# A pre-norm FFN–attention–FFN block: an issue moved behind a wait, and queues written in another order

## The chip, the cores and the metric

The kernel runs on the 8 cores of one Trainium2 chip. Each core computes one of 8 batch entries by itself, with all weights; no core talks to another. The metric is the device time of the slowest core in microseconds (us). A core has TensorE (PE in the rows; PEld is its weight load), VectorE (DVE), ScalarE (ACT), GpSimd (POOL) and SyncE (SP), each with its own queue of instructions taken in order, and 16 DMA engines.

## The reference, cut to what matters

Per batch entry, x is 256 rows of 256 numbers, float32.

```python
x = x + 0.5 * ffn(layernorm(x))
x = x + attn(layernorm(x))
x = x + 0.5 * ffn(layernorm(x))

def ffn(x):            # base product and a gated low-rank part, 64 rows of A in 32 pairs
    g = repeat(sigmoid(x @ router_W.T), 2) + biases
    top_v, top_i = top_k(g, 8)
    gating = scatter(top_v, top_i) / sum(top_v) * 8
    return x @ base_W.T + 2.0 * ((x @ A.T) * gating @ B.T)

def attn(x):           # 16 heads, latent queries (192) and latent keys/values (64)
    q = rmsnorm(x @ w_qa.T, g_qa) @ w_qb.T          # per head: 128 plain, 64 rotary
    ckv, k_pe = split(x @ w_kva.T)
    k, v = split(rmsnorm(ckv, g_kva) @ w_kvb.T)     # per head: 128 keys, 128 values
    q_pe, k_pe = rotary(q_pe), rotary(k_pe)         # k_pe is shared by all heads
    p = softmax(causal([q, q_pe] @ [k, k_pe].T / sqrt(192)))
    return concat_heads(p @ v) @ w_o.T
```

## The kernel before, in words

The 256 rows are two tiles of 128 rows, t = 0 and t = 1. Everything stays in on-chip memory. The queue of each engine is written out by hand: `ORDER` (lines 63 to 111) holds, for each of four engines, a list of words `stage.t.i`, and each engine's block walks its list and issues the instructions of each stage (for TensorE lines 983 to 1023). Between engines only semaphores order the work. So a stage that waits holds up everything behind it in its engine's list.

The stages, in the order of the data:

- *First FFN* (suffix f): `norm_f` takes mean and variance on VectorE (L551, L555), `shift_f` subtracts the mean (L529), GpSimd makes the reciprocal root (L331 to L337). `turn_x_f` transposes x on TensorE (L766), ScalarE copies it out (L400). `route_f` (L788) gives the gate's and A's products, `base_f` (L799) the base product. `gate_f.t.0` to `.6` is the top-8 gating on VectorE (L562 to L590); step 2 adds the biases (L569) and waits for the load of `gains`. `turn_h_f` transposes the gated low-rank part h, ScalarE copies it (L393), `lora_f` multiplies it (L809), and `add_f` makes x1 (L597).
- *Weights for attention*: `gains` makes gdiag on VectorE (L536, L537), a product on TensorE (L771) and a copy on ScalarE. `center` sums the FFN weights on TensorE (L779) and makes the centred weights of the second FFN on VectorE (L544). `absorb.part.c` multiplies the plain query weights with the key weights, 4 heads at a time (L857); ScalarE rounds the product to a high part (L423), VectorE makes the low part (L651). `rotary_w.0.c` rounds the rotary query weights: the high part on ScalarE (L429), the low part on GpSimd (L353). `wvo` multiplies value and output weights (L872).
- *Latents*: `norm_q`, `shift_q` (L526, writes q_shifted), `turn_x_q`, `qkv` (L829), `raw` (L604), `squares`, `rms`, `latents` (transposes; ScalarE L412 the high part, VectorE L624, L627 the low part), `key_rotary`, `keys`, `keys_low`.
- *Queries*: `chunk.t.c` gives 4 heads (5 matmuls, L891); ScalarE copies them out (L442), `rotate` is shared by VectorE (L670, L671) and GpSimd (L360, L364), `turn_q` transposes.
- *Attention*: in groups of 4 heads (t = 0) or 2 (t = 1): `scores` (L921; VectorE takes the row's extreme, L682), `exps` (ScalarE, L459), `invert`, `scale_p` (VectorE), `turn_p` (transposes, ScalarE copies them to probT, L468), `values` (L952), `o` (high and low part), `project.t.i` (L967, L970), `add_p` makes x2 (L710).
- *Second FFN* (suffix b): as the first, without `shift`; `add_b`, and the store.

`fill` and `keep` are matmuls on constants whose result nobody reads; `keep` waits for all probabilities to be copied.

Loads are issued by SP in one list (lines 294 to 308), without waits; only `gains` and the lora weights are issued by ScalarE (lines 479 and 480), ahead of its list of stages. What is needed early comes first: x, the identity, the routing and base weights, then `qb_nope[:, 0:4]` and `wk_raw` (for `absorb.*.0`), `rotary_raw[:, :, 0:4]` (for `rotary_w.0.0`), and `qkv_wt`.

Of the kernel before, what the change touches and what calls it, by code (L numbers as in the profile page):

```python
# [64 lines left out]
        fill.0.8 fill.0.18 fill.0.0 fill.0.20 fill.0.10 fill.0.11 fill.0.7 fill.0.12 fill.0.3 turn_x_f.0.0  # L65
        turn_x_f.1.0 route_f.0.0 route_f.1.0 fill.0.1 fill.0.17 base_f.0.0 base_f.1.0 turn_h_f.0.0 gains.0.0
        fill.0.16 lora_f.0.0 turn_h_f.1.0 absorb.0.0 absorb.1.0 lora_f.1.0 turn_x_q.0.0 center.0.0 qkv.0.0
        turn_x_q.1.0 fill.0.13 latents.0.0 qkv.1.0 chunk.0.0 latents.1.0 absorb.0.1 absorb.1.1 chunk.1.0
        keys.0.0 absorb.0.2 absorb.1.2 absorb.0.3 turn_q.0.0 chunk.0.1 absorb.1.3 turn_q.1.0 chunk.0.2 keys.1.0
        scores.0.0 chunk.0.3 turn_q.0.1 wvo.0.0 scores.0.1 turn_q.0.2 chunk.1.1 turn_q.0.3 scores.0.2 chunk.1.2  # L70
        turn_p.0.0 scores.0.3 chunk.1.3 turn_p.0.1 scores.1.0 turn_q.1.1 scores.1.1 wvo.0.1 values.0.0
        values.0.1 wvo.0.2 turn_p.0.2 scores.1.2 turn_q.1.2 scores.1.3 turn_p.0.3 values.0.2 wvo.0.3 values.0.3
        turn_p.1.0 scores.1.4 turn_q.1.3 scores.1.5 turn_p.1.1 project.0.0 turn_p.1.2 project.0.1 turn_p.1.3
        values.1.0 values.1.1 values.1.2 scores.1.6 turn_p.1.4 scores.1.7 turn_x_b.0.0 turn_p.1.5 values.1.3
        values.1.4 values.1.5 turn_p.1.6 project.1.0 turn_p.1.7 route_b.0.0 values.1.6 values.1.7 project.1.1
        project.1.2 project.1.3 turn_h_b.0.0 turn_x_b.1.0 route_b.1.0 keep.0.2 base_b.0.0 keep.0.0 lora_b.0.0
        base_b.1.0 turn_h_b.1.0 lora_b.1.0
    """,
    "scalar": """
        turn_x_f.0.0 turn_x_f.1.0 gate_f.0.0 gate_f.1.0 turn_h_f.0.0 gains.0.0 turn_h_f.1.0 rotary_w.0.0  # L80
        absorb.0.0 turn_x_q.0.0 rotary_w.0.1 turn_x_q.1.0 squares.0.0 latents.0.0 squares.1.0 latents.1.0
        chunk.0.0 absorb.0.1 chunk.1.0 rotary_w.0.2 rotary_w.0.3 keys.0.0 absorb.0.2 turn_q.0.0 chunk.0.1
        absorb.0.3 turn_q.1.0 chunk.0.2 chunk.0.3 turn_q.0.1 exps.0.0 turn_q.0.2 keys.1.0 chunk.1.1 turn_q.0.3
        exps.0.1 chunk.1.2 turn_p.0.0 exps.0.2 wvo.0.0 chunk.1.3 turn_p.0.1 exps.0.3 turn_q.1.1 wvo.0.1 o.0.0
        exps.1.0 wvo.0.2 turn_p.0.2 turn_q.1.2 exps.1.1 turn_p.0.3 exps.1.2 o.0.1 turn_p.1.0 wvo.0.3 exps.1.3
        turn_p.1.1 turn_q.1.3 exps.1.4 turn_p.1.2 exps.1.5 turn_p.1.3 turn_p.1.4 exps.1.6 turn_p.1.5 o.1.0
        exps.1.7 turn_x_b.0.0 turn_p.1.6 o.1.1 turn_p.1.7 gate_b.0.0 o.1.2 o.1.3 turn_x_b.1.0 gate_b.1.0
        turn_h_b.0.0 turn_h_b.1.0
    """,
    "vector": """  # L90
        norm_f.0.0 norm_f.1.0 norm_f.0.1 shift_f.0.0 norm_f.1.1 shift_f.1.0 gate_f.0.0 gate_f.0.1 gate_f.1.0
        gate_f.0.2 gains.0.0 gate_f.0.3 gate_f.0.4 gate_f.0.5 gate_f.1.1 gate_f.0.6 gate_f.1.2 gate_f.1.3
        gate_f.1.4 gate_f.1.5 gate_f.1.6 add_f.0.0 norm_q.0.0 norm_q.0.1 shift_q.0.0 add_f.1.0 norm_q.1.0
        norm_q.1.1 shift_q.1.0 absorb.0.0 raw.0.0 latents.0.0 key_rotary.0.0 raw.1.0 keys.0.0 key_rotary.1.0
        latents.1.0 center.0.0 rotate.0.0 keys.1.0 absorb.0.1 rotate.1.0 absorb.0.2 absorb.0.3 turn_q.1.0
        rotate.0.1 scores.0.0 keys_low.0.0 rotate.0.2 rotate.0.3 scores.0.1 invert.0.0 scale_p.0.0 scores.0.2
        rotate.1.1 invert.0.1 scale_p.0.1 keys_low.1.0 scores.0.3 rotate.1.2 wvo.0.0 rotate.1.3 scores.1.0
        invert.0.2 scale_p.0.2 invert.0.3 turn_q.1.1 scores.1.1 scale_p.0.3 o.0.0 wvo.0.1 invert.1.0 scores.1.2
        scale_p.1.0 turn_q.1.2 scores.1.3 invert.1.1 wvo.0.2 scale_p.1.1 invert.1.2 wvo.0.3 scale_p.1.2
        invert.1.3 scores.1.4 scale_p.1.3 o.0.1 turn_q.1.3 invert.1.4 scores.1.5 add_p.0.0 norm_b.0.0 invert.1.5  # L100
        scale_p.1.4 scale_p.1.5 scores.1.6 norm_b.0.1 scores.1.7 invert.1.6 scale_p.1.6 o.1.0 invert.1.7
        scale_p.1.7 o.1.1 gate_b.0.0 gate_b.0.1 o.1.2 gate_b.0.2 gate_b.0.3 o.1.3 gate_b.0.4 gate_b.0.5
        gate_b.0.6 add_p.1.0 norm_b.1.0 norm_b.1.1 gate_b.1.0 gate_b.1.1 gate_b.1.2 gate_b.1.3 gate_b.1.4
        gate_b.1.5 gate_b.1.6 add_b.0.0 add_b.1.0
    """,
    "gpsimd": """
        norm_f.0.0 norm_f.1.0 rotary_w.0.0 norm_q.0.0 rotary_w.0.1 norm_q.1.0 rms.0.0 rms.1.0 rotate.0.0
        rotate.1.0 rotary_w.0.2 rotary_w.0.3 rotate.0.1 rotate.0.2 rotate.0.3 rotate.1.1 rotate.1.2 rotate.1.3
        norm_b.0.0 norm_b.1.0
    """,  # L110
}


def stages(engine):

# [973 lines left out]
```

## Time and profile before

| | |
|---|---|
| median of 3 runs | 80.56 us (79.8 to 81.03) |
| the profiled execution | 80.08 us |
| its span, slowest core (the eight: 77.5 to 78.3) | 78.3 us |
| granted TensorE clock, mean per core | 0.991 to 1.000 |
| busy: TensorE, VectorE, ScalarE, GpSimd | 70.9, 54.9, 46.6, 25.8 us |
| DMA | 7.56 MB, nearly all of it in the first 28 us |

The rows of the trace are of the slowest core, in microseconds from the first instruction (its span). A timeline row is: start, duration, engine, line, operation, output<-input, shapes, how many instructions are merged, and in brackets the idle time before the first of them with what ended it ("issue": nothing that the profile shows). Instructions of an engine overlap a little: the next one starts before the one before has ended.

### The profile page before, as it was taken

What the parts mean: (1) busy time and instruction counts of PE and PEld (TensorE: products, weight loads), DVE (VectorE), ACT (ScalarE), POOL (GpSimd) and SP (SyncE); (2) the same over time, 40 slices, a digit from 0 to 9 for tenths busy, and PEclk for the clock granted to TensorE, in tenths of its full rate; (3) what the DMA queues carried; (4) which work ended last, traced back from release to release, by engine and by line L of the source; (5) the groups of instructions that cost most, each with busy time, mean ns of one, the idle gap of its engine ahead of it and who ended that gap; (6) DMA issues with size and microseconds to landing.
All of it is one profiled execution on the core that took longest, in us unless ns stands there. A gap on an engine that the chain in (4) does not pass through costs nothing.

```text
span 78.3 us, 1858 instructions; the slowest of 8 cores (77.5 to 78.3 us)
## 1 busy us (share of the span) xinstructions
PE 70.9 (91%) x610; PEld 59.4 (76%) x610; DVE 54.9 (70%) x229; ACT 46.6 (60%) x140; POOL 25.8 (33%) x52
## 2 busy tenths in 40 slices
PE   4999989699999799999999999999999999969830
PEld 4998857465769588788899779799999899939510
DVE  0250989954899327776698999989979775873720
ACT  6104136315659873587999999998952996312000
POOL 5063003787268993780384700000000500013000
PEclk9999999999999999999999999999999999999999
DMA  1979999999996200000000000000000000000011
GB/s 26 221 162 202 314 385 389 393 220 313 398 312 243 88 15 0 13 0 0 0 4 8 0 0 0 4 0 0 0 8 0 0 0 0 8 0 0 0 67 67
DMA packets 3321, 7.56 MB, mean 96 GB/s; under 512 B 560, under 2 KB 1904, under 8 KB 3184
## 3 DMA queue, kind: packets, MB, share of 16 engines
q1 hardware_dynamic: 3088, 7.31, 29.4%
q10 hardware_dynamic: 224, 0.13, 0.9%
q8 instruction: 5, 0.08, 0.5%
q14 instruction: 4, 0.03, 0.2%
HBM read 7.18 MB, written 0.26 MB: 95 GB/s over the span
## 4 chain that ended last, share of the span: by engine, by line
PE 69%; DVE 12%; DMA 6%; issue 4%; ACT 4%; SPq 1%; DVEq 0%
PE bank L766 15%; PE bank L921 12%; PE bank L891 11%; PE bank L952 6%; DMA fw<-in_ffn_w 6%; PE bank L872 5%; PE bank L967 4%; PE bank L857 3%; PE bank L788 2%; PE bank L799 2%; PE bank L809 2%; PE bank L970 2%; DVE q_shifted L526 2%; PE bank L779 2%; PE bank L829 1%
## 5 line engine op out<-in xcount | busy, mean ns | idle before, releaser
L459 ACT ACTIVATE qb_nope<-qb_nope,low 128x128 f32<-128x128 f32 (+1 forms) x32 | 14.3, 458 | 0.9 <-DVE low L682 0.9
L682 DVE CUSTOM_DVE_ANT_0 qb_nope<-bank,consts 128x128 f32<-128x128 f32 (+1 forms) x32 | 9.8, 351 | 2.6 <-issue 2.6
L697 DVE TENSOR_TENSOR qb_nope<-qb_nope,inv 128x512 f32<-128x512 f32 x12 | 8.6, 724 | 0.2
L468 ACT COPY probT<-bank 128x512 f32<-128x512 f32 x12 | 7.0, 584 | 2.5 <-PE bank L766 2.5
L331 POOL TENSOR_SCALAR b_var<-b_mv 128x1 f32<-128x1 f32 x2 | 0.4, 219 | 24.3 <-DVE b_mv L555 24.3
L442 ACT ACTIVATE qnat<-bank,rms 128x512 f32<-128x512 f32 x8 | 5.5, 688 | 3.9 <-PE bank L891 3.9
L364 POOL TENSOR_TENSOR qnat<-qr 128x256 f32<-128x256 f32 x8 | 5.9, 732 | 5.7 <-DVE qr L671 5.7
L766 PE MATMUL bank<-consts,qb_nope 128*128 128x128 f32 x48 | 7.4, 276 | 0.0
L353 POOL TENSOR_TENSOR wq_lo<-rotary_raw,wq_hi 128x512 fp32r<-128x512 f32 x4 | 5.0, 1272 | 6.8 <-ACT wq_hi L429 6.8
L360 POOL TENSOR_TENSOR qr<-qnat,consts 128x256 f32<-128x256 f32 x8 | 6.4, 795 | 2.6 <-ACT qnat L442 2.2
L891 PE MATMUL bank<-wq_hi,qlT 128*128 128x512 f32 x16 | 7.0, 438 | 0.1
L975 PE MATMUL bank<-warm_src 128*128 128x128 f32 x26 | 5.6, 384 | 1.1 <-POOL rms_eps L319 1.1
L952 PE MATMUL bank<-probT,kc 128*64 128x128 f32 x96 | 6.5, 277 | 0.0
L459 ACT ACTIVATION_READ_ACCUMULATOR qb_nope<-qb_nope,low 128x1 f32 x32 | 6.4, 200 | 0.0
L891 PE MATMUL bank<-wq_lo,qlT 128*128 128x512 f32 x16 | 6.3, 395 | 0.0
L766 PEld LDWEIGHTS bank<-consts,qb_nope 128*128 128x128 f32 x48 | 5.4, 141 | 1.0 <-issue 0.7
L952 PEld LDWEIGHTS bank<-probT,kc 128*64 128x64 f32 x96 | 5.3, 137 | 0.9 <-issue 0.5
L975 PEld LDWEIGHTS bank<-warm_src 128*128 128x128 f32 x26 | 5.1, 288 | 1.1 <-POOL rms_eps L319 1.0
L857 PEld LDWEIGHTS bank<-wk_raw,qb_nope 128*64 128x64 f32 x128 | 4.2, 138 | 1.5 <-issue 1.3
L921 PE MATMUL bank<-keyT_hi,qT_hi 128*128 128x256 f32 x16 | 5.2, 324 | 0.0
L857 PE MATMUL bank<-wk_raw,qb_nope 128*64 128x64 f32 x128 | 4.6, 225 | 0.6 <-issue 0.6
L766 PE MATMUL bank<-consts,qnat 128*128 128x128 f32 x32 | 4.9, 276 | 0.0
(150 smaller groups left out, 179.9 us busy)
## 6 DMA issues: line engine op xcount, KB each, us to landing
wo_t<-in_wo_t SPq DMA_DIRECT2D x1, 2048.0 KB, 18.9
qb_nope<-in_qb_nope SPq DMA_DIRECT2D x2, 384.0 KB, 7.0
qb_nope<-in_qb_nope SPq DMA_DIRECT2D x1, 768.0 KB, 10.1
wk_raw<-in_wk SPq DMA_DIRECT2D x1, 512.0 KB, 7.3
rotary_raw<-in_rotary SPq DMA_DIRECT2D x2, 256.0 KB, 7.6
rotary_raw<-in_rotary SPq DMA_DIRECT2D x1, 512.0 KB, 12.0
wv_raw<-in_wv SPq DMA_DIRECT2D x1, 512.0 KB, 19.3
qkv_wt<-in_qkv_w SPq DMA_DIRECT2D x1, 320.0 KB, 7.8
```

The lines of the kernel that those rows point to most:

```text
L360: nc.gpsimd.tensor_tensor(qr1[:, n % 2], qnat[:, n % QBUF, :, KL:KD], cos_t[:, t, :].unsqueeze(1).broadcast_to([P, HG, DR]), ALU.mult).the ...
L364: nc.gpsimd.tensor_tensor(qnat[:, n % QBUF, :, KL:KD], qr1[:, n % 2], qr2[:, n % 2], ALU.add).then_inc(rot_ready, 1)
L459: last = nc.scalar.activation(prob[:, n % BUF, part], neg[:, n % BUF, part], ACT.Exp, scale=-1.0, bias=low[:, t, h:h + 1], accum_out=den[: ...
L468: nc.scalar.copy(probT[:, n % BUF, :], probT_ps[:]).then_inc(probT_ready, 1)
L682: last = nc.vector.tensor_tensor_reduce(neg[:, n % BUF, part], score_ps[n % 2][:, part], mask[:, S - width:S], 1.0, BIG, ALU.add, ALU.min, ...
L697: nc.vector.tensor_tensor(by_head, by_head, inv[:, t, heads].unsqueeze(2).broadcast_to([P, GROUP[t], width]), ALU.mult).then_inc(prob_read ...
L766: return nc.tensor.transpose(dst, src, ident)
L857: last = mm(bank[two * QT:(two + 1) * QT, at:at + KL], qb_nope[:, h, rows], wk_raw[:, h, :], start=True, stop=True)
L891: last = mm(chunk_ps[:], q, w[:, part, heads, :].rearrange("p h c -> p (h c)"), start=(k == 0), stop=(k == len(parts) - 1))
L921: last = mm(score_ps[n % 2][:, j * width:(j + 1) * width], q[:, h, :], key[:, 0:width], start=(k == 0), stop=(k == len(parts) - 1))
L952: last = mm(o_ps[t][part][two * KL:(two + 1) * KL, pair * P:(pair + 1) * P], kc[:, k, 0:KL], probT[:, n % BUF, j * width + k * P:j * width ...
L975: mm(score_ps[1][:, 0:P], warm_src[:], warm_src[:], start=True, stop=True)
```

## The change

Three things. ScalarE waits for x to have landed before it issues the loads of `gains` (biases and gains) and of the lora weights. Of SP's loads, the first part of `qb_nope` goes behind `wk_raw` and the first part of `rotary_raw`. And all four lists of `ORDER` are written anew; among the moves: on GpSimd both first rotary roundings go behind `norm_q` of both tiles, and `rotary_w.0.2` goes between the rotations of the two tiles; on VectorE `gains` goes from the middle of the first gate to the end of the second, and `center` from behind `latents.1.0` to the front of it; on TensorE `center` goes from between `turn_x_q.0.0` and `qkv.0.0` to behind `latents.0.0`, `absorb.*.0` behind `lora_f.1.0`, and near the end `project.1.0` to behind `turn_p.1.7`. No stage's instructions change. The number of `fill` stages falls from 13 to 11, that of `keep` rises from 2 to 4.

```diff
 ORDER = {
     "tensor": """
-        fill.0.8 fill.0.18 fill.0.0 fill.0.20 fill.0.10 fill.0.11 fill.0.7 fill.0.12 fill.0.3 turn_x_f.0.0
-        turn_x_f.1.0 route_f.0.0 route_f.1.0 fill.0.1 fill.0.17 base_f.0.0 base_f.1.0 turn_h_f.0.0 gains.0.0
-        fill.0.16 lora_f.0.0 turn_h_f.1.0 absorb.0.0 absorb.1.0 lora_f.1.0 turn_x_q.0.0 center.0.0 qkv.0.0
-        turn_x_q.1.0 fill.0.13 latents.0.0 qkv.1.0 chunk.0.0 latents.1.0 absorb.0.1 absorb.1.1 chunk.1.0
-        keys.0.0 absorb.0.2 absorb.1.2 absorb.0.3 turn_q.0.0 chunk.0.1 absorb.1.3 turn_q.1.0 chunk.0.2 keys.1.0
-        scores.0.0 chunk.0.3 turn_q.0.1 wvo.0.0 scores.0.1 turn_q.0.2 chunk.1.1 turn_q.0.3 scores.0.2 chunk.1.2
-        turn_p.0.0 scores.0.3 chunk.1.3 turn_p.0.1 scores.1.0 turn_q.1.1 scores.1.1 wvo.0.1 values.0.0
...
-        values.1.0 values.1.1 values.1.2 scores.1.6 turn_p.1.4 scores.1.7 turn_x_b.0.0 turn_p.1.5 values.1.3
-        values.1.4 values.1.5 turn_p.1.6 project.1.0 turn_p.1.7 route_b.0.0 values.1.6 values.1.7 project.1.1
-        project.1.2 project.1.3 turn_h_b.0.0 turn_x_b.1.0 route_b.1.0 keep.0.2 base_b.0.0 keep.0.0 lora_b.0.0
-        base_b.1.0 turn_h_b.1.0 lora_b.1.0
+        fill.0.9 fill.0.10 fill.0.15 fill.0.12 fill.0.20 fill.0.13 fill.0.6 fill.0.4 fill.0.5 turn_x_f.0.0
+        fill.0.0 turn_x_f.1.0 route_f.0.0 route_f.1.0 base_f.0.0 base_f.1.0 turn_h_f.0.0 lora_f.0.0 turn_h_f.1.0
+        fill.0.14 lora_f.1.0 absorb.0.0 absorb.1.0 turn_x_q.0.0 gains.0.0 turn_x_q.1.0 qkv.0.0 qkv.1.0
+        latents.0.0 center.0.0 latents.1.0 chunk.0.0 absorb.0.1 absorb.1.1 chunk.1.0 keys.0.0 absorb.0.2
+        absorb.1.2 chunk.0.1 turn_q.0.0 keys.1.0 absorb.0.3 absorb.1.3 chunk.0.2 turn_q.1.0 scores.0.0 chunk.0.3
+        turn_q.0.1 wvo.0.0 wvo.0.1 turn_q.0.2 chunk.1.1 scores.0.1 turn_q.0.3 scores.0.2 chunk.1.2 turn_p.0.0
+        scores.0.3 scores.1.0 chunk.1.3 turn_q.1.1 scores.1.1 turn_p.0.1 values.0.0 wvo.0.2 values.0.1
...
+        turn_p.1.3 values.1.1 values.1.2 turn_p.1.4 turn_x_b.0.0 scores.1.7 turn_p.1.5 values.1.3 route_b.0.0
+        turn_p.1.6 values.1.4 values.1.5 values.1.6 turn_p.1.7 project.1.0 values.1.7 project.1.1 project.1.2
+        project.1.3 keep.0.1 turn_x_b.1.0 route_b.1.0 keep.0.3 turn_h_b.0.0 base_b.0.0 base_b.1.0 lora_b.0.0
+        turn_h_b.1.0 keep.0.5 keep.0.4 lora_b.1.0
     """,
     "scalar": """
-        turn_x_f.0.0 turn_x_f.1.0 gate_f.0.0 gate_f.1.0 turn_h_f.0.0 gains.0.0 turn_h_f.1.0 rotary_w.0.0
-        absorb.0.0 turn_x_q.0.0 rotary_w.0.1 turn_x_q.1.0 squares.0.0 latents.0.0 squares.1.0 latents.1.0
...
-        exps.0.1 chunk.1.2 turn_p.0.0 exps.0.2 wvo.0.0 chunk.1.3 turn_p.0.1 exps.0.3 turn_q.1.1 wvo.0.1 o.0.0
...
+        turn_x_f.0.0 turn_x_f.1.0 gate_f.0.0 gate_f.1.0 turn_h_f.0.0 turn_h_f.1.0 rotary_w.0.0 turn_x_q.0.0
+        gains.0.0 absorb.0.0 turn_x_q.1.0 rotary_w.0.1 latents.0.0 squares.0.0 latents.1.0 squares.1.0 chunk.0.0
...
+        exps.0.1 chunk.1.2 turn_p.0.0 exps.0.2 exps.0.3 turn_q.1.1 wvo.0.1 turn_p.0.1 chunk.1.3 exps.1.0 o.0.0
...
     """,
     "vector": """
-        norm_f.0.0 norm_f.1.0 norm_f.0.1 shift_f.0.0 norm_f.1.1 shift_f.1.0 gate_f.0.0 gate_f.0.1 gate_f.1.0
-        gate_f.0.2 gains.0.0 gate_f.0.3 gate_f.0.4 gate_f.0.5 gate_f.1.1 gate_f.0.6 gate_f.1.2 gate_f.1.3
-        gate_f.1.4 gate_f.1.5 gate_f.1.6 add_f.0.0 norm_q.0.0 norm_q.0.1 shift_q.0.0 add_f.1.0 norm_q.1.0
-        norm_q.1.1 shift_q.1.0 absorb.0.0 raw.0.0 latents.0.0 key_rotary.0.0 raw.1.0 keys.0.0 key_rotary.1.0
-        latents.1.0 center.0.0 rotate.0.0 keys.1.0 absorb.0.1 rotate.1.0 absorb.0.2 absorb.0.3 turn_q.1.0
...
-        scale_p.1.7 o.1.1 gate_b.0.0 gate_b.0.1 o.1.2 gate_b.0.2 gate_b.0.3 o.1.3 gate_b.0.4 gate_b.0.5
-        gate_b.0.6 add_p.1.0 norm_b.1.0 norm_b.1.1 gate_b.1.0 gate_b.1.1 gate_b.1.2 gate_b.1.3 gate_b.1.4
...
+        norm_f.0.0 norm_f.1.0 norm_f.0.1 shift_f.0.0 norm_f.1.1 shift_f.1.0 gate_f.0.0 gate_f.0.1 gate_f.0.2
+        gate_f.1.0 gate_f.0.3 gate_f.1.1 gate_f.0.4 gate_f.0.5 gate_f.1.2 gate_f.0.6 gate_f.1.3 gate_f.1.4
+        gate_f.1.5 gains.0.0 gate_f.1.6 add_f.0.0 norm_q.0.0 norm_q.0.1 shift_q.0.0 add_f.1.0 norm_q.1.0
+        norm_q.1.1 shift_q.1.0 absorb.0.0 raw.0.0 raw.1.0 latents.0.0 key_rotary.0.0 center.0.0 latents.1.0
+        key_rotary.1.0 keys.0.0 rotate.0.0 keys.1.0 absorb.0.1 rotate.1.0 absorb.0.2 keys_low.0.0 absorb.0.3
...
+        norm_b.0.1 o.1.2 gate_b.0.0 o.1.3 gate_b.0.1 gate_b.0.2 add_p.1.0 norm_b.1.0 gate_b.0.3 norm_b.1.1
+        gate_b.0.4 gate_b.0.5 gate_b.0.6 gate_b.1.0 gate_b.1.1 gate_b.1.2 gate_b.1.3 gate_b.1.4 gate_b.1.5
...
     """,
     "gpsimd": """
-        norm_f.0.0 norm_f.1.0 rotary_w.0.0 norm_q.0.0 rotary_w.0.1 norm_q.1.0 rms.0.0 rms.1.0 rotate.0.0
-        rotate.1.0 rotary_w.0.2 rotary_w.0.3 rotate.0.1 rotate.0.2 rotate.0.3 rotate.1.1 rotate.1.2 rotate.1.3
+        norm_f.0.0 norm_f.1.0 norm_q.0.0 norm_q.1.0 rotary_w.0.0 rotary_w.0.1 rms.0.0 rms.1.0 rotate.0.0
+        rotary_w.0.2 rotate.1.0 rotary_w.0.3 rotate.0.1 rotate.0.2 rotate.0.3 rotate.1.1 rotate.1.2 rotate.1.3
         norm_b.0.0 norm_b.1.0
     """,
 }
...
             load(fw[:, :, RA:FW], ffn_w[:, :, RA:FW], base_w_loaded)
-            load(qb_nope[:, 0:4], qb_nope_in[:, 0:4], qb_nope_loaded[0])
             load(wk_raw[:], wk, wk_loaded)
             load(rotary_raw[:, :, 0:4], rotary_in[:, :, 0:4], rotary_loaded[0])
+            load(qb_nope[:, 0:4], qb_nope_in[:, 0:4], qb_nope_loaded[0])
             load(qkv_wt[:], qkv_w, qkv_w_loaded)
...
             nc.scalar.activation(table_warm[:], nhalf[:], ACT.Exp)
+            act.wait_ge(x_loaded, 16)
             act.dma_start(gains[:], gains_in).then_inc(gains_loaded, 16)
             act.dma_start(lora_t[0:R, :], lora_b).then_inc(lora_loaded, 16)
```

## Rows read from the trace of the kernel before

**Rows 1.** Busy time by stretch: length, engines with counts, PEclk, DMA share, GB/s.

```profile
35.00:45.00 10.00, 10.00 (x80) 8.77 (x79) 8.40 (x45) 9.34 (x34) 4.90 (x7) 1.00 0.01 2
45.00:58.00 13.00, 13.00 (x128) 11.68 (x124) 12.62 (x47) 11.78 (x34) 0.00 (x0) 1.00 0.01 2
```

**Rows 2.** Timeline of the first microseconds: an SP issue, transposes, copy, routing.

```profile
4.10 0.55 SPq L292 DMA_DIRECT2D rotary_raw<-in_rotary  x1
...
5.05 1.06 PE L766 MATMUL bank<-consts,f_shifted 128*128 128x128 f32 x4
...
5.72 0.80 ACT L400 COPY f_xT<-bank 128x256 f32<-128x256 f32 x2 [3.50 <-PE bank L766]
...
6.25 1.40 PEld L788 LDWEIGHTS bank<-fw,f_xT 128*128 128x128 f32 x8 [0.54 <-DMA fw<-in_ffn_w]
```

**Rows 3.** DMA issues: what, queue, count, KB each, median us from issue to landing.

```profile
rotary_raw<-in_rotary SPq DMA_DIRECT2D x2, 256.0 KB, 7.6
...
gains<-in_gains ACTq DMA_DIRECT2D x1, 65.0 KB, 2.6
...
lora_t<-in_lora_b ACTq DMA_DIRECT2D x1, 64.0 KB, 4.1
```

**Rows 4.** Timeline of VectorE: bias addition, the gdiag products, add of x1.

```profile
8.33 0.23 DVE L569 TENSOR_TENSOR f_val<-f_sig,gains 128x64 f32<-128x64 f32 x1
...
8.47 0.28 DVE L536 TENSOR_SCALAR gdiag<-consts,gains 128x128 f32<-128x128 f32 x1
8.67 0.28 DVE L537 TENSOR_SCALAR gdiag<-consts,gains 128x128 f32<-128x128 f32 x1
...
11.75 0.48 DVE L597 SCALAR_TENSOR_TENSOR x<-bank,f_half_rstd,x_sb 128x256 f32<-128x256 f32 x1 [0.17 <-PE bank L809]
```

**Rows 5.** Timeline: a GpSimd rounding, both q_shifted, VectorE's step of center.

```profile
12.92 1.27 POOL L353 TENSOR_TENSOR wq_lo<-rotary_raw,wq_hi 128x512 fp32r<-128x512 f32 x1 [6.16 <-ACT wq_hi L429]
12.95 1.39 DVE L526 TENSOR_SCALAR q_shifted<-x,q_mv 128x256 f32<-128x256 f32 x1
...
15.44 0.35 DVE L526 TENSOR_SCALAR q_shifted<-x,q_mv 128x256 f32<-128x256 f32 x1
...
22.09 0.89 DVE L544 SCALAR_TENSOR_TENSOR fw_b<-bank,fw 128x704 f32<-128x704 f32 x1
```

**Rows 6.** Timeline from absorb to chunk 1.0, TensorE and ScalarE.

```profile
11.95 1.15 PE L857 MATMUL bank<-wk_raw,qb_nope 128*64 128x64 f32 x32
12.06 0.28 ACT L393 ACTIVATE f_hT<-bank 128x128 f32<-128x128 f32 x1 [0.64 <-PE bank L766]
...
13.15 0.59 ACT L423 CAST wq_hi<-bank 128x512 fp32r<-128x512 f32 x1 [0.31 <-PE bank L857]
...
14.73 1.35 PE L779 MATMUL bank<-fw,warm_src 128*128 128x352 f32 x4
...
14.93 0.37 ACT L400 COPY q_xT<-bank 128x256 f32<-128x256 f32 x1 [1.19 <-PE bank L766]
...
15.91 1.24 PE L829 MATMUL bank<-qkv_wt,q_xT 128*128 128x320 f32 x4
...
22.11 0.19 PEld L891 LDWEIGHTS bank<-wq_hi,qlT 128*128 128x128 f32 x1 [0.24 <-DVE qlT L627]
```

**Rows 7.** The chain of waits near the end: one full projection, start and us.

```profile
64.07 0.95 PE bank L967 x8
65.02 0.48 PE bank L970 x4
```

**Rows 8.** Timeline near the end: last transposes, routing, values, residual add.

```profile
65.34 0.60 PE L766 MATMUL bank<-consts,qb_nope 128*128 128x128 f32 x4
...
65.77 0.58 PE L788 MATMUL bank<-fw_b,b_xT 128*128 128x96 f32 x4
...
66.29 1.09 PE L952 MATMUL bank<-probT,kc 128*64 128x128 f32 x16
...
69.04 0.42 DVE L710 TENSOR_TENSOR x<-bank,x 128x256 f32<-128x256 f32 x1
```

## The prediction before the result

> **What bounds the kernel now.** I read the busy time by stretches first. From 35 to 58 us TensorE is busy without a break, VectorE for 84 to 97% and ScalarE for 91 to 93%, at a granted clock of 1.00, the level of 2.4 GHz [rows 1]. So the middle is a pipeline bound by work: a new order can't shorten it much, it can only let it begin and end earlier. The timeline and the chain of waits then show three places outside it.
>
> First, the start. TensorE turns x at 5.05 us, and the first routing product waits 0.54 us for its weights, until 6.25; the copy that feeds it began at 5.72 and takes 0.4 (two in 0.80), so it could start at about 6.1 [rows 2].
>
> Second, the way from the first FFN to the latents. VectorE's gating runs one short instruction after another, and two gdiag products stand in the middle of it [rows 4]. The subtraction of the mean from x1 (q_shifted) took 1.39 us for tile 0 and 0.35 for tile 1, at the same shape; the long one began 0.03 us after GpSimd had started a rotary rounding of 1.27 us, and ended 0.15 after it [rows 5]. Then center, four matmuls, stands between the transposes of x1 and the projection qkv of tile 0, and chunk 1.0 starts at 22.11, after a wait for the low half of the latents of tile 1 [rows 6].
>
> Third, the end: from the last projection of a full part at 64.07 [rows 7] to the residual add of tile 1 at 69.04 [rows 8]. Everything behind that add is one chain of short steps.
>
> **The start, part by part.** The gains and lora loads leave the front of the DMA engines; they are issued when x has landed, at about 3.45 instead of 1.0. This helps the routing weights, but a routing product before 6.1 has no operand: at most 0.15 gained. Against it, the new order puts a warm-up matmul pair between the two transposes of x. The four matmuls there take 1.06, some 0.21 each [rows 2], so tile 1's move 0.43 back and the first routing product, behind them, starts at about 6.35: 0.1 later than before. Bounds: 0.15 gained to 0.3 lost; I take 0.1 lost, as TensorE takes its queue in order and those rows are the nearest. Two warm-up stages less between routing and base change nothing, as base has time until the gate is done. The two issues cost ScalarE nothing: it waits for the first transposes until 5.72 [rows 2].
>
> The gains are first used by the bias addition at 8.33 [rows 4]. Their load took 2.6 us, the lora load 4.1 [rows 3]: 3.45 plus either is 6.05 or 7.55, both in time, and lora is used after 11. Of the SP loads, wk and the first rotary part (768 KB) now come ahead of the first qb_nope part, which takes the place that the first rotary part had: issued at 4.10 [rows 2], landed 7.6 later [rows 3], 11.7. Its user absorb started at 11.95 [rows 6] and now stands behind lora of tile 1, at 12.75. That hides it, with 1 us of cover; without it absorb and all behind it is late one for one.
>
> **The gate.** The gdiag products (0.20 from one to the next, 0.4 together) move behind most of the gating of tile 1, but a bias addition and a reciprocal of tile 1 fill part of the gap. I take 0.2 gained for tile 0 (bounds 0 and 0.4). With the 0.1 lost above, the add of x1 comes at 11.65 instead of 11.75 [rows 4].
>
> **The stall of q_shifted.** Both rotary roundings go behind norm_q of both tiles on GpSimd, so at 12.85 only its short instructions run there and q_shifted takes 0.35: it ends at 13.2 instead of 14.34, 1.14 earlier. lora of tile 1 now stands ahead of absorb; the copy that it needs was there at 12.34 [rows 6], so it runs at 12.3 instead of after absorb's end at 13.1, and the second q_shifted ends at 14.7 instead of 15.79. What is late next is TensorE: lora to 12.75, absorb's 32 matmuls 1.15 to 13.9, and only then the transposes of x1. ScalarE copies them at 14.35 instead of 14.93 [rows 6]: about half of the 1.14 is passed on. ScalarE then copies the gains, the absorbed weights (0.59) and x1 of tile 1 (0.37), to 16.1. qkv of tile 0, now behind the transposes of tile 1, runs from 15.2, that of tile 1 from 16.2 to 17.4 (1.24 for four matmuls).
>
> Latents 0 are turned at 17.4. center (1.35 with its end, 1.2 to the next start) follows and hides their copy (0.37) and rounding (two VectorE steps of 0.28, as in rows 4). Latents 1 at 18.9, chunk 0.0 to 20.2, two absorb stages 1.1 to 21.3. VectorE meanwhile: key rotary of tile 0 to 19.5, center's 0.89 [rows 5] to 20.4, latents 1 to 21.0. The roundings on GpSimd run from 15.5 to 18.1; what is behind them there is due at 18.9. So chunk 1.0 starts at 21.3 instead of 22.11: 0.8 gained, with TensorE the later of two near limits. Bounds: 0.3, if center's VectorE step, now ahead of latents 1, pushes them half a microsecond further; 1.2, if the whole stall comes through.
>
> **The middle.** TensorE's work is as before, but for the warm-up stages in front. The order carries wvo.0.1 into the wait for the first probabilities and pulls scores.1.0 ahead. Following each queue with the durations of before, I find TensorE waiting nowhere for more than a tenth, but with margins of 0.3 to 0.5 at scores.1.3 and values.0.1, where ScalarE now runs exps.0.2 and exps.0.3 back to back. I take 0.35 gained; bounds 0.9 gained and 0.8 lost (all that the head gave).
>
> Here the rows on q_shifted [rows 5] bear against the change too: the roundings don't go away, rotary_w.0.2 now runs between two rotations on GpSimd. If it blocks the rotation products of tile 1 on VectorE as q_shifted was blocked, that is at most one rounding, 1.27. Behind those products stands the rounding of absorb 2, which waits for a copy about 1.1 later, so I cost it at 0.15 inside the 0.35, and keep 1.27 as the bound.
>
> The Trainium skill, SBUF — State Buffer, section Who interferes with whom, has such a rule: a Vector instruction with two SBUF inputs is blocked for the whole of a GpSimd instruction that reads SBUF, not slowed. [...]
>
> **The end.** From 64.07 to 69.04 are 4.97 us. The work in it: two times 1.43 of projection (0.95 and 0.48 [rows 7]), transposes 0.45 to the next start, routing 0.5, values 0.9 [rows 8], in all 4.7; so 0.3 is idle, where the values wait for ScalarE's copy of the probabilities. The new order puts a whole project.1.0 between the last transposes and the last values, which covers that copy. I take 0.35 gained with a little from the spread of VectorE's work; bounds 0 and 0.5. The gate of tile 0 is now spread around the add; its h has the wait for tile 1's routing, some 2 us, as cover, and without that would be on the path. Two more keep stages run where TensorE waits: nothing.
>
> **Sum.** 0.8 + 0.35 + 0.35 = 1.5 us. The profiled execution took 80.08 us (its span 78.3 and 1.8 around it), so 78.6. The median of before lies 0.48 above that execution: 79.1. Own bounds: 78.0 to 79.9.
>
> **Rivals.** *The gains come late* (slower). Their load now competes with a crowded SP queue. If it takes what an SP load of those microseconds took, 7.6 [rows 3], it lands at 11.05, 2.7 after its use; the gate waits, and the time is 79.1 + 2.7 = 81.8. It begins to cost from a landing at 8.33 on, turns the sign from 9.8 on, and is over 2% slower from 11.4 on. Against it: those SP loads stood behind each other, and both ScalarE loads took 2.6 and 4.1. Chance 0.11, of it 0.07 over 2%.
>
> *The collision moves* with the roundings: a rotation product is blocked and its cover is missing. 1.27 is given back: 80.35. For it rows 5, against it the cover of 1.1. Chance 0.13. [...]
>
> *The middle doesn't pass the head start on*: VectorE (12.62 of 13) or ScalarE (9.34 of 10) [rows 1] binds, at the margins named, and 1.15 is lost. Only the end's 0.35 stays: 80.2. Chance 0.21.
>
> *The forecast*: 0.55, of which 0.42 below 78.95, 2% under the median (2% is about what a measurement of this kernel can tell from no change), as its bounds reach further down than up. Faster 0.42; same 0.13 + 0.13 + 0.21 + 0.04 = 0.51; slower 0.07. The forecast's own range is 78.0 to 79.9; the whole one takes in both rivals of no change: 77.9 to 80.9.
>
> **What would show it.** q_shifted of tile 0 at 0.35, ending near 13.2; chunk 1.0 at 21.3; the add of tile 1 near 67.5, with no wait between the last transposes and the last values. Wrong would be: a wait for DMA ahead of the bias addition; a rotation product or a q_shifted of 1 us; TensorE below 9 tenths between 35 and 58 us; the copy of x1 not before 14.9.

## The result, and the profile after

The changed kernel is slower: the ratio of its time to that of the kernel before is 1.053 (95% interval 1.039 to 1.067). The profiled execution took 84.17 us, with a span of 82.4 us on the slowest core (79.2 to 82.4 over the eight), against 78.3 (77.5 to 78.3) before. The median of its four runs, 87.88 us, is lifted by two of 91 to 93 us in which whole groups of cores showed a lower granted clock (some 0.83); the ratio leaves such runs out. Predicted were 79.1 us, in a range of 77.9 to 80.9.

First the issues of the loads, answering to [rows 3] (columns as there):

```profile
qb_nope<-in_qb_nope SPq DMA_DIRECT2D x2, 384.0 KB, 10.0
...
gains<-in_gains ACTq DMA_DIRECT2D x1, 65.0 KB, 8.5
...
lora_t<-in_lora_b ACTq DMA_DIRECT2D x1, 64.0 KB, 10.3
```

The gains took 8.5 us to land where the sum had 2.6, the lora weights 10.3 where it had 4.1. On the eight cores it was 5.7 to 8.5 and 6.4 to 10.3. The first two parts of qb_nope took 10.0 (median), where the sum had 7.6. The timeline shows the issue and who waits; the bias addition answers to [rows 4], the last three rows to [rows 5], [rows 6] and [rows 8], the routing product to [rows 2]:

```profile
3.72 0.39 ACTq L480 DMA_DIRECT2D gains<-in_gains  x1
...
5.36 1.44 SPq L292 DMA_DIRECT2D rotary_raw<-in_rotary  x1
...
6.29 1.13 PE L789 MATMUL bank<-fw,f_xT 128*128 128x96 f32 x8 [0.28 <-DMA fw<-in_ffn_w]
...
6.84 3.33 SPq L292 DMA_DIRECT2D consts<-in_consts  x1
...
12.34 0.22 DVE L570 TENSOR_TENSOR f_val<-f_sig,gains 128x64 f32<-128x64 f32 x1 [4.43 <-DMA gains<-in_gains]
...
17.41 0.35 DVE L527 TENSOR_SCALAR q_shifted<-x,q_mv 128x256 f32<-128x256 f32 x1
...
26.55 0.19 PEld L892 LDWEIGHTS bank<-wq_hi,qlT 128*128 128x128 f32 x1
...
73.43 0.42 DVE L711 TENSOR_TENSOR x<-bank,x 128x256 f32<-128x256 f32 x1 [0.50 <-PE bank L971]
```

VectorE's bias addition runs at 12.34 instead of 8.33 [rows 4]: 4.0 us late. q_shifted of tile 0 is short, as forecast, but at 17.41. Chunk 1.0 starts at 26.55 instead of 22.11 [rows 6], the add of tile 1 at 73.43 instead of 69.04 [rows 8]. So all of the loss, 4.4 us, is there by chunk 1.0; from chunk 1.0 to that add it is 46.88 us, before 46.93.

On three other cores (0, 5 and 6) the lora weights are late as well: TensorE waits 1.3 to 2.1 us for them, longest on core 5, whose span of 81.9 us is the second longest. Its timeline:

```profile
13.44 1.22 PE L810 MATMUL bank<-lora_t,f_hT 128*128 128x256 f32 x2 [2.12 <-DMA lora_t<-in_lora_b]
```

The packets of the two queues, by stretch, show where the gains were (q1 is SyncE's, q10 ScalarE's; queue, packets, MB, share of 16 engines). From 4 to 8 us only one row stands there:

```profile
q1 hardware_dynamic: 630, 0.87, 96.4%
```

and from 8 to 13 us two:

```profile
q1 hardware_dynamic: 452, 0.74, 73.7%
q10 hardware_dynamic: 212, 0.12, 12.2%
```

ScalarE issued at 3.72, and for 4 us not one packet of its queue moved, while SyncE's issues had grown to 1.44 and 3.33 us each from 0.55. On the other seven cores ScalarE's first packets moved between 6 and 8 us; on core 1 SyncE's issues up to 8 us stayed at 0.55 to 0.7, and the gains took 6.3 us all the same. The second consequence shows in the busy time by stretch (columns as in [rows 1]):

```profile
8.00:10.00 2.00, 1.41 (x7) 0.90 (x5) 0.00 (x0) 0.00 (x0) 0.00 (x0) 1.00 0.74 103
10.00:15.00 5.00, 0.47 (x2) 0.23 (x2) 2.63 (x21) 0.28 (x1) 0.00 (x0) 0.66 0.91 221
15.00:19.00 4.00, 3.97 (x35) 2.77 (x37) 2.62 (x9) 0.79 (x2) 1.10 (x3) 0.57 0.97 327
19.00:22.00 3.00, 3.00 (x24) 2.10 (x21) 1.50 (x7) 2.03 (x5) 2.43 (x5) 1.00 1.10 412
```

TensorE worked 0.47 us of the five behind 10, and its granted clock fell: 0.66 there and 0.57 in the next four, near the lower level of 1.2 GHz, just as its work came back.

### The profile page after: what moved, and what is told of

It is laid out like the page before. It is cut to its first block, busy times and chain, and to the rows that moved or that the text cites. A ratio compares the mean times of both kernels' runs of the same rounds, so it can differ in the third digit from the quotient of the medians.

```text
span 82.4 us, 1858 instructions; the slowest of 8 cores (79.2 to 82.4 us)
## 1 busy us (share of the span) xinstructions
PE 72.1 (88%) x610; PEld 59.6 (72%) x610; DVE 52.4 (64%) x229; ACT 46.9 (57%) x140; POOL 26.2 (32%) x52
## 4 chain that ended last, share of the span: by engine, by line
PE 78%; DMA 14%; DVE 3%; issue 1%; ACT 1%; DVEq 0%
PE bank L767 15%; PE bank L892 12%; PE bank L922 12%; DMA gains<-in_gains 10%; PE bank L953 7%; PE bank L858 5%; PE bank L968 5%; PE bank L873 5%; PE bank L810 4%; DMA x_sb<-in_x 4%; PE bank L830 3%; PE bank L971 2%; PE bank L800 2%; PE bank L789 2%; PE bank L780 1%
## 5 line engine op out<-in xcount | busy, mean ns | idle before, releaser
L698 DVE TENSOR_TENSOR qb_nope<-qb_nope,inv 128x512 f32<-128x512 f32 x12 | 8.1, 685 | 0.1
L976 PE MATMUL bank<-warm_src 128*128 128x128 f32 x22 | 5.1, 406 | 1.1 <-POOL rms_eps L319 1.1
L393 ACT ACTIVATE f_hT<-bank 128x128 f32<-128x128 f32 x2 | 0.6, 278 | 8.4 <-PE bank L767 8.4
L767 PE MATMUL bank<-consts,f_h 128*128 128x128 f32 x2 | 0.9, 434 | 4.7 <-DVE f_h L591 4.7
```

The costliest lines, as they stand in the source:

```text
L698: nc.vector.tensor_tensor(by_head, by_head, inv[:, t, heads].unsqueeze(2).broadcast_to([P, GROUP[t], width]), ALU.mult).then_inc(prob_read ...
L767: return nc.tensor.transpose(dst, src, ident)
L976: mm(score_ps[1][:, 0:P], warm_src[:], warm_src[:], start=True, stop=True)
```

## The experiments

**What the loss is.** Theory: the gains stand behind SyncE's backlog, the gate waits, and the clock falls on top. Rivals: the new queues or the new order of SyncE's loads cost the time; or ScalarE's issue is slow whenever it comes late. First the changed kernel without the wait:

```diff
-            act.wait_ge(x_loaded, 16)
             act.dma_start(gains[:], gains_in).then_inc(gains_loaded, 16)
```

> The changed kernel, with only ScalarE's wait for x taken out again. Theory A (the wait alone makes the loss: the gains land at 9 to 12 us instead of under 4, the gate stands still, and TensorE's clock falls): gains land by 4, the bias addition runs at about 8, no clock below 1.00 on the slowest core, and the time is 78.6 to 79.6, below the kernel before. Rival B (the new queues and load order cost time by themselves): 80.5 or more, even with the gains in time.

Measured: 1.003 (0.997 to 1.008). One line, which holds back both loads, is the whole loss. But the kernel doesn't come out below the one before, as the theory had it; what takes the forecast gain is looked for further down. Then that line alone, in the kernel before:

```diff
+            act.wait_ge(x_loaded, 16)
             act.dma_start(gains[:], gains_in).then_inc(gains_loaded, 16)
```

> The kernel before with only ScalarE's wait for x added. Theory A: the gains land 5.7 to 8.5 us after an issue at 3.5, the first gate waits for them for 1 to 4 us, TensorE's clock falls to 1.2 GHz for some microseconds behind it, and the time is 83 to 86. Rival B: at most 81.5, as in the old order the gains would come in time or the gate be covered.

Measured: 1.048 (1.038 to 1.058); the gains took 5.6 to 9.0 us to land, and the slowest core's timeline has

```profile
11.69 0.23 DVE L570 TENSOR_TENSOR f_val<-f_sig,gains 128x64 f32<-128x64 f32 x1 [3.60 <-DMA gains<-in_gains]
```

Next, the changed kernel with SyncE holding its loads from wk on until the gains are there:

```diff
             load(fw[:, :, RA:FW], ffn_w[:, :, RA:FW], base_w_loaded)
+            sp.wait_ge(gains_loaded, 16)
             load(wk_raw[:], wk, wk_loaded)
```

> The changed kernel with its wait, but SP holds its loads from wk on until the gains have landed. Theory C (the gains are late because SP's loads are already in front of them on the DMA engines): the gains land under 3.5 us after their issue, before 7.3; the loads behind them come about 3 us later, so absorb waits for qb_nope by 1 to 2.5 us: 80 to 82. Rival D (the gains are slow because the late issue itself or the small packets are slow at that hour): 5.5 us or more from issue to landing again, 84 or more.

Measured: 1.049 (1.039 to 1.059), the rival's time (84.5 us, not 80 to 82), but for another reason. The gains now land 3.0 to 3.4 us after their issue, and no gate waits. So the backlog is the cause, not the time of the issue; where in it the load waited no view shows. But everything behind the hold is late (timeline of the slowest core):

```profile
7.70 0.22 DVE L571 TENSOR_TENSOR f_val<-f_sig,gains 128x64 f32<-128x64 f32 x1
...
16.44 1.87 PE L859 MATMUL bank<-wk_raw,qb_nope 128*64 128x64 f32 x30 [4.20 <-DMA qb_nope<-in_qb_nope]
```

Last, the changed kernel with 18 more warm-up stages on TensorE while the gate waits, which parts the two consequences:

```diff
-... base_f.0.0 base_f.1.0 turn_h_f.0.0 ...
+... base_f.0.0 base_f.1.0 fill.0.40 ... fill.0.57 turn_h_f.0.0 ...
```

> The changed kernel with 18 more fill stages (36 matmuls on constants, about 3.9 us at full clock) ahead of the transpose of h, so that TensorE is busy while the gate waits for the gains. Theory A in two parts (the wait costs 1.5 to 4.5 us by its length, and 1 to 3 us more by the lower clock behind it): the gains land as late as before, the granted clock stays 1.00 behind them, and the time is 1 to 2.5 us under the changed kernel, 82 to 83.5. Rival: the clock costs nothing, as later stages have room for it: 84 to 85, as the changed kernel.

Measured: 1.033 (1.025 to 1.041). The gains are as late as ever (bias addition at 12.38 on the slowest core), but the clock stays (busy time by stretch):

```profile
10.00:15.00 5.00, 4.35 (x38) 4.03 (x37) 2.58 (x21) 0.28 (x1) 0.00 (x0) 1.00 0.93 224
15.00:19.00 4.00, 3.77 (x45) 2.57 (x46) 3.15 (x12) 1.31 (x4) 1.71 (x5) 1.00 0.97 280
```

So of the 5.3% some 3.3 are the wait and 2 the clock, about 1.6 us, by the midpoints of intervals that just touch. That is the split of the slowest core, where the added stages are over (13.93) when h is there (13.98). On the other seven cores the gains land earlier, and the added stages hold up the transpose of h by 0.8 to 2.3 us; there the run doesn't part the two.

**What the other parts do.** The new queues alone, with the old loads and no wait (against the kernel before):

```diff
-ORDER = {...as before...}
+ORDER = {...as after...}
```

> The changed kernel without ScalarE's wait and with the load order of before: the four new queues alone. Theory E (the new queues gain 1 to 1.5 us, and the new load order takes it back, because the first part of qb_nope lands at 12.7 to 13.7 and absorb, then the transposes of x1, wait for it): qb_nope lands under 12, absorb waits for no load, chunk 1.0 starts at 20.7 to 21.5 on most cores, and the time is 78.7 to 79.6, below the kernel before. Rival F (the queues gain nothing by themselves, or lose in the middle what the head gains): 80.2 to 80.9, as without the wait.

Measured: 1.000 (0.995 to 1.006), the rival's number. The same with both early loads issued by SyncE behind the base weights:

```diff
             load(fw[:, :, RA:FW], ffn_w[:, :, RA:FW], base_w_loaded)
+            load(gains[:], gains_in, gains_loaded)
+            load(lora_t[0:R, :], lora_b, lora_loaded)
...
-            act.dma_start(gains[:], gains_in).then_inc(gains_loaded, 16)
-            act.dma_start(lora_t[0:R, :], lora_b).then_inc(lora_loaded, 16)
```

> The new queues, the load order of before, and the gains and lora loads issued by SP behind the base weights instead of by ScalarE. Theory C (a load is late by what stands ahead of it on the DMA engines, not by its hour): the gains land by 7.5, in time for the bias addition, and the routing weights land a little earlier than with ScalarE's early issue; 78.5 to 79.6. Rival D (a load of these small packets at that hour is late wherever it stands): the gains land after 8.5 and the gate waits, 80.5 or more.

Measured: 1.002 (0.997 to 1.008), not the expected gain. Routing starts at 5.98 to 6.44 us on the eight cores instead of 6.45 to 7.98 in the run before, so ScalarE's early loads do hold up the routing weights; but four gates wait up to 1.3 us, and on core 4 a rotary rounding waits 4.5. The kernel before with the new order of loads:

```diff
-            load(qb_nope[:, 0:4], qb_nope_in[:, 0:4], qb_nope_loaded[0])
             load(wk_raw[:], wk, wk_loaded)
             load(rotary_raw[:, :, 0:4], rotary_in[:, :, 0:4], rotary_loaded[0])
+            load(qb_nope[:, 0:4], qb_nope_in[:, 0:4], qb_nope_loaded[0])
```

> The kernel before with only the new load order. Theory E: qb_nope lands at 12 to 13.7, the old queue wants it at about 12, ahead of lora of tile 1, so absorb waits up to 1.5 us and lora behind it: 80.8 to 81.8. Rival F: as before, within half a microsecond.

Measured: 1.015 (1.007 to 1.024): in the old queues this part costs. Absorb waits on four cores, worst on the slowest (timeline):

```profile
14.65 1.29 PE L857 MATMUL bank<-wk_raw,qb_nope 128*64 128x64 f32 x32 [2.65 <-DMA qb_nope<-in_qb_nope]
```

The kernel before with GpSimd's roundings moved alone:

```diff
-        norm_f.0.0 norm_f.1.0 rotary_w.0.0 norm_q.0.0 rotary_w.0.1 norm_q.1.0 rms.0.0 rms.1.0 rotate.0.0
+        norm_f.0.0 norm_f.1.0 norm_q.0.0 norm_q.1.0 rotary_w.0.0 rotary_w.0.1 rms.0.0 rms.1.0 rotate.0.0
```

> The kernel before with only GpSimd's list changed: both first rotary roundings behind norm_q of both tiles. Theory G (the 1.39 us of q_shifted was the collision with the rounding): q_shifted takes 0.35 both times, and the transposes of x1 tile 0 start about 1 us earlier; then center and the copy of the absorbed weights are late next, so the time is 79.6 to 80.4, 0.3 to 0.9 below the kernel before. Rival (the long q_shifted had another cause): 1.3 us or more again, and the time as before.

Measured: 1.003 (0.996 to 1.010). q_shifted takes 0.35 on all eight cores, for both tiles, so the rounding was what held it; but no time comes of it, against the expectation. The trace of before, read core by core, suggests why. The 1.39 of [rows 5] is on cores 2, 5 and 6 only; on cores 0 and 3 tile 1's is held instead (1.12 and 0.74), on cores 1, 4 and 7 neither. On core 0 the timeline is:

```profile
12.92 0.35 DVE L526 TENSOR_SCALAR q_shifted<-x,q_mv 128x256 f32<-128x256 f32 x1
...
13.94 0.62 ACT L429 CAST wq_hi<-rotary_raw 128x512 fp32r<-128x512 f32 x1 [1.64 <-DMA rotary_raw<-in_rotary]
14.64 1.27 POOL L353 TENSOR_TENSOR wq_lo<-rotary_raw,wq_hi 128x512 fp32r<-128x512 f32 x1 [7.69 <-ACT wq_hi L429]
...
14.94 1.12 DVE L526 TENSOR_SCALAR q_shifted<-x,q_mv 128x256 f32<-128x256 f32 x1
...
15.43 0.83 PEld L829 LDWEIGHTS bank<-qkv_wt,q_xT 128*128 128x128 f32 x4 [0.90 <-DMA qkv_wt<-in_qkv_w]
```

Its rounding comes later because its load does, and ScalarE and TensorE wait for loads instead. All eight cores end between 77.5 and 78.3 us, the three without a stall at 77.5, 77.7 and 78.2.

**What the queues give when no load is late.** To take the loads out, x is loaded last, behind all weights, and TensorE starts its warm-up behind them too; both kernels have the old load order and no wait on ScalarE.

```diff
-            load(x_sb[:], x, x_loaded)
             load(consts[:, 0:C_MASK], consts_in[:, 0:C_MASK], ident_loaded)
...
             load(wv_raw[:], wv, wv_loaded)
+            sp.wait_ge(wv_loaded, 16)
+            sp.wait_ge(wo_loaded, 16)
+            load(x_sb[:], x, x_loaded)
...
             pe.wait_ge(pool_consts, 3)
+            pe.wait_ge(wv_loaded, 16)
```

> The kernel before with all weights loaded first: x is loaded when the last weights have landed, so no load is late for anything; the time is some 25 to 30 us longer for that, on purpose. Only the distance from the landing of x to the end counts. Theory (the old queues wait for loads in places, and for the rounding on GpSimd): from the first transpose of x to the end 71 to 73 us, some 0.5 to 1.5 less than in the kernel before (73.2). Rival (loads cost the old queues nothing): the same 73.2 +- 0.3.

> As the run with the old queues and x loaded last, but with the new queues (their load order is the old one, and ScalarE has no wait before its loads). Theory (the new queues are shorter by what was predicted, and late loads hide it in the real kernel): 1.0 to 1.7 us shorter than with the old queues. Rival (the new queues are no shorter even when no load is late, so what was predicted of middle and end was wrong): within 0.4 us of it.

Measured, in us from the first VectorE step on x, on the cores where routing comes soonest behind that step (2.35 to 2.36; four of the eight with the old queues, three with the new; rows of cores 7 and 2 below). On the others it takes 2.6 to 2.8, but from chunk 1.0 to the second add all eight agree within 0.04.

| | old queues | new queues | difference |
|---|---|---|---|
| to chunk 1.0 | 17.76 | 16.83 | -0.93 |
| chunk 1.0 to the end of project.0.1 | 34.45 | 34.00 | -0.45 |
| from there to the second add | 11.81 | 12.89 | +1.08 |
| to the end of the span | 72.91 | 72.64 | -0.27 |

By its own expectation the run with the old queues takes 71.5 from the first transpose of x to the end (core 7), 73.2 before (slowest core): late loads cost the old queues some 1.7 us there. The new queues are 0.27 shorter than the old, the rival's number: what the head gains the tail gives back.

One stage, turn_p.1.2 (0.36), stands ahead of the end of project.0.1 in the old order and behind it in the new, so the work of the two stretches differs by -0.09 and +0.72. Timeline of the old queues:

```profile
37.88 1.39 DVE L528 TENSOR_SCALAR q_shifted<-x,q_mv 128x256 f32<-128x256 f32 x1
...
47.05 0.50 PE L893 MATMUL bank<-wq_hi,qlT 128*128 128x512 f32 x1
...
81.50 0.60 PE L768 MATMUL bank<-consts,qb_nope 128*128 128x128 f32 x4
82.03 1.53 PE L954 MATMUL bank<-probT,kc 128*64 128x128 f32 x24
83.49 0.39 PE L923 MATMUL bank<-keyT_hi,qT_hi 128*128 128x256 f32 x1
...
86.23 1.53 PE L954 MATMUL bank<-probT,kc 128*64 128x128 f32 x24
...
89.61 0.60 PE L768 MATMUL bank<-consts,qb_nope 128*128 128x128 f32 x4
90.05 0.58 PE L790 MATMUL bank<-fw_b,b_xT 128*128 128x96 f32 x4
90.56 1.09 PE L954 MATMUL bank<-probT,kc 128*64 128x128 f32 x16
```

and of the new:

```profile
37.55 0.35 DVE L528 TENSOR_SCALAR q_shifted<-x,q_mv 128x256 f32<-128x256 f32 x1
...
45.99 0.50 PE L893 MATMUL bank<-wq_hi,qlT 128*128 128x512 f32 x1
...
79.99 0.60 PE L768 MATMUL bank<-consts,qb_nope 128*128 128x128 f32 x4
80.52 0.66 PE L954 MATMUL bank<-probT,kc 128*64 128x128 f32 x8
...
82.44 1.09 PE L954 MATMUL bank<-probT,kc 128*64 128x128 f32 x16
...
85.45 0.66 PE L954 MATMUL bank<-probT,kc 128*64 128x128 f32 x8
...
87.09 1.53 PE L954 MATMUL bank<-probT,kc 128*64 128x128 f32 x24
...
90.56 0.66 PE L954 MATMUL bank<-probT,kc 128*64 128x128 f32 x8
```

The stall of q_shifted is there on all eight cores with the old queues and on none with the new, and the head gains 0.93. That is the expected mechanism, though the other moves of the head are in the 0.93 too. In the tail TensorE shows no idle row in either, yet takes 0.72 more. The 64 products of values stand in three stretches in the old order and in five in the new. The step from transposes to values takes 0.53 (81.50 to 82.03), that from transposes to routing 0.44 (89.61 to 90.05); from its start to the next row a stretch of 16 products takes 1.02, one of 8 takes 0.59. Added up by kind of work, the new tail spends 0.32 more on transposes (turn_p.1.2 taken off), 0.31 on values and 0.09 on projections. Two stages were moved to have three stretches of values again, new queues otherwise:

```diff
-... turn_p.1.2 values.1.0 scores.1.6 turn_p.1.3 values.1.1 ... turn_p.1.5 values.1.3 route_b.0.0 turn_p.1.6 values.1.4 ...
+... turn_p.1.2 scores.1.6 turn_p.1.3 values.1.0 values.1.1 ... turn_p.1.5 route_b.0.0 turn_p.1.6 values.1.3 values.1.4 ...
```

> As the run with the new queues and x loaded last, but two stages of TensorE move: values.1.0 behind turn_p.1.3 (beside values.1.1), values.1.3 behind turn_p.1.6 (beside values.1.4). So from chunk 1.0 to the last projection TensorE goes between stages with 128 columns of weights and stages with 64 columns (absorb, wvo, values) 16 times, as in the old queues, and not 20 times; the work is the same. Theory (each such change of form costs TensorE some 0.15 us, and four more of them took back 0.62 us of the 0.92 that the head gained): from chunk 1.0 to the second add_p 46.25 us on an undisturbed core, not 46.88. Rival (the 0.6 us is something else, for instance order effects between ScalarE and TensorE): 46.8 to 46.9, or more where the moved stages now wait.

Measured, from chunk 1.0 to the second add: 47.12, where the old queues have 46.26 and the new 46.89; a miss. On core 6, transposes and values do take 0.24 and 0.18 less than with the new queues, but TensorE now waits for ScalarE:

```profile
88.79 0.63 PE L768 MATMUL bank<-consts,qb_nope 128*128 128x128 f32 x4 [0.34 <-ACT probT L470]
```

Then the whole old tail behind the new head and middle (TensorE's part is shown; ScalarE's and VectorE's lists go with it):

```diff
-... turn_p.1.1 project.0.0 project.0.1 turn_p.1.2 values.1.0 scores.1.6 ...
+... turn_p.1.1 project.0.0 turn_p.1.2 project.0.1 turn_p.1.3 values.1.0 values.1.1 ...
```

> x loaded last; the new queues up to the first projection, and from there on the old ones: TensorE from project.0.0, ScalarE from turn_p.1.2, VectorE from add_p.0.0. Theory (the new tail has the two more stretches of values, each 0.3 us, and nothing else of the middle is slower): an undisturbed core takes 46.2 us from chunk 1.0 to the second add_p instead of 46.88, and 72.0 to 72.1 us from its first VectorE instruction to the end, instead of 72.65 with all new queues and 72.92 with all old ones. Rival (the loss lies ahead of the projections): 46.8 and 72.6.

Measured: 46.79, the rival's number. From project.0.1 on it is 11.82, as with the old queues; ahead of it TensorE now loses about 0.6 (34.97 against 34.00 and the 0.36 of turn_p.1.2), among it 0.5 in the low products of the projections and a wait for VectorE. Each time TensorE was relieved, ScalarE or VectorE took over. Which of their steps is the one that binds was not followed further.

**A version that is faster, by half a per cent.** New queues, loads by due time, no wait on ScalarE; ScalarE's first two rotary roundings also move back, the first behind the copies of x1, and on GpSimd `rms` of tile 0 goes between the two (the loads, against the run with the new queues alone):

```diff
             load(fw[:, :, 0:RA], ffn_w[:, :, 0:RA], route_w_loaded)
+            load(gains[:], gains_in, gains_loaded)
             load(fw[:, :, RA:FW], ffn_w[:, :, RA:FW], base_w_loaded)
+            load(lora_t[0:R, :], lora_b, lora_loaded)
             load(qb_nope[:, 0:4], qb_nope_in[:, 0:4], qb_nope_loaded[0])
             load(wk_raw[:], wk, wk_loaded)
+            load(qkv_wt[:], qkv_w, qkv_w_loaded)
             load(rotary_raw[:, :, 0:4], rotary_in[:, :, 0:4], rotary_loaded[0])
-            load(qkv_wt[:], qkv_w, qkv_w_loaded)
+            load(consts[:, C_MASK:C_ALL], consts_in[:, C_MASK:C_ALL], tables_loaded)
             load(rotary_raw[:, :, 4:8], rotary_in[:, :, 4:8], rotary_loaded[1])
-            load(consts[:, C_MASK:C_ALL], consts_in[:, C_MASK:C_ALL], tables_loaded)
...
-            act.dma_start(gains[:], gains_in).then_inc(gains_loaded, 16)
-            act.dma_start(lora_t[0:R, :], lora_b).then_inc(lora_loaded, 16)
```

> The new queues, without ScalarE's wait for x; SyncE issues the gains between the routing and the base weights and the lora weights behind the base weights, then the first qb_nope part, wk, qkv_wt, the first rotary part, the rotary tables. On ScalarE the first rotary rounding goes behind the copies of x1, the second behind the squares. Theory (the new queues gain in the head, but late loads take it back): routing starts at 5.9 to 6.5 us and the bias addition has no load wait over 0.6 on most cores, ScalarE's and TensorE's waits for rotary_raw and qkv_wt fall under 0.5, chunk 1.0 starts near 21.0, and the ratio to the kernel before is 0.98 to 0.995. Rival (the new queues gain nothing whatever the loads do): chunk 1.0 may come at 21, but the ratio stays at 1.00 +- 0.005.

Measured: 0.997 (0.992 to 1.002), the rival's number. Chunk 1.0 comes 16.8 to 17.6 us behind the first VectorE step (17.7 to 18.7 before), but from there to the second add it is 46.9 to 48.95, and on the slowest core a late part of rotary_raw holds ScalarE for 2.5. With the two stages of values moved and those late loads cut smaller:

```diff
-            load(qb_nope[:, 8:16], qb_nope_in[:, 8:16], qb_nope_loaded[2])
-            load(rotary_raw[:, :, 8:16], rotary_in[:, :, 8:16], rotary_loaded[2])
+            load(qb_nope[:, 8:12], qb_nope_in[:, 8:12], qb_nope_loaded[2])
+            load(rotary_raw[:, :, 8:12], rotary_in[:, :, 8:12], rotary_loaded[2])
+            load(qb_nope[:, 12:16], qb_nope_in[:, 12:16], qb_nope_loaded[3])
+            load(rotary_raw[:, :, 12:16], rotary_in[:, :, 12:16], rotary_loaded[3])
```

> The kernel with the new queues and loads by due time, with the same two stages of TensorE moved, and with the last loads of qb_nope and rotary_raw (8 heads each) cut into parts of 4 heads, issued in turn. If the regrouping gives back 0.6 us and no late load hides it, a core takes 72.1 to 72.8 us from its first VectorE instruction to the end (74.0 to 74.9 in the kernel before), and the ratio is 0.975 to 0.99. Rival (late loads keep the slowest core where it is): 0.995 to 1.005.

Measured: 1.000 (0.995 to 1.006), again the rival's. And the due-time loads (uncut) with the old tail, edited as in the run with x loaded last:

> The kernel with the new queues and loads by due time, with the same old tail. Of the 0.9 us that the head gains nothing is given back in the tail; late loads stay. Theory (what the run with x loaded last shows is passed on): ratio 0.983 to 0.993. Rival (late loads hide the rest as well): 0.994 to 1.005.

Measured: 0.995 (0.991 to 0.998), at the near end of the rival's range: late loads hide most of the rest as well. It is the one version whose interval lies below the kernel before, by half a per cent; its cores end at 76.5 to 78.1 us.

## Why the prediction was wrong

- **The gains, "both in time".** This step failed, and it alone made the loss: without the wait the ratio is 1.003. 3.45 + 2.6 used a duration of loads issued at 1.0 us, with nearly nothing ahead of them. The term was 5.7 to 8.5 on the eight cores. The lora term failed with it: 4.1 became 6.4 to 10.3, and TensorE waited on three cores. The first rival, at a chance of 0.11, had named the mechanism and its price by SyncE's rows (7.6, a landing at 11.05, 81.8 us); the landing was 12.24 and the time 84.17. "Both ScalarE loads took 2.6 and 4.1", the argument against it, came from the one condition that the change takes away.
- **The clock** was in no term and no rival. A gate that stands still leaves TensorE without work, and in the changed kernel what came after began near the lower level (0.57): about 1.6 us of the loss, by the run with added warm-up stages.
- **The start.** A gain of at most 0.15 came from one core of one execution. On the eight cores of the changed kernel routing starts at 6.0 to 6.4 us. With both loads at the front it was 6.2 to 6.8 in the execution of [rows 2], and 5.8 to 7.9 in the changed kernel without the wait. So getting them out of the way is worth over a microsecond on some cores of some executions, and still far less than it costs.
- **"1 us of cover" for absorb.** Without the wait, qb_nope landed at 12.7 to 13.7 where it was not in time, not at 11.7, and absorb waited up to 1.2 us on six cores. The load that moves back in the queue moves into a busier time, so its old duration was too short a term.
- **The head, 0.8.** Near what is gained where no load is late: 0.93. But the price of the stall, 1.14, was read from the slowest core as if it set the time. Five of eight cores did not have that stall, three of them none at all, and took as long, and the run that takes it away alone is at 1.003. So it was one of several near limits.
- **The middle, 0.35, and the end, 0.35.** With x loaded last 0.09 is gained up to project.0.1, and 0.72 lost behind it (a longer stretch than the prediction's end): in all 0.63 lost where 0.70 was to be gained. The kernels themselves show it: from chunk 1.0 to the second add it is 46.26 to 46.36 us on cores 1, 4 and 7 before (46.9 to 47.5 on the others), and 46.87 to 46.89 on all eight after. "So 0.3 is idle" took the difference of 4.97 and a sum of rows for a wait. In the kernel before no row of TensorE from 64.07 to the add has idle time before it. What the sum lacked is work: the values take 1.02 to the next row, not 0.9, and from that row to the add the last projections take 1.73, not 1.43. The row (timeline of before):

```profile
67.31 0.39 PE L967 MATMUL bank<-wvo_hi,oT_hi 128*128 128x256 f32 x1
```

- **The new tail.** Transposes and values take more TensorE time in it, in more and shorter stretches; which step binds it stays open. The third rival, a middle that does not pass the head start on, comes near what is left without the wait (80.2 us, and 1.003 measured), but by luck: there chunk 1.0 comes 17.6 to 18.7 us behind the first VectorE step, 17.7 to 18.7 before, so there is hardly a head start to pass on.
- **The collision** did not move: no VectorE rotation took over 0.83 us, which the kernel before has too, and the time from chunk 1.0 to the add is 46.87 us on seven of eight cores without the wait.

The Trainium skill, DMA: Bandwidth & Descriptors, section Queues, rings and completion order, has each DMA engine take turns between the queues that it has work for, packet by packet. By that rule gains that had reached the engines would have had their turn between SyncE's packets. The trace shows no such turn: no packet of ScalarE's queue in 4 us against 630 of SyncE's. Whether that queue had work for the engines by then no view shows, so the run neither bears the rule out nor contradicts it.

## What to carry to other kernels

Price a load by rows that had the same queue ahead of them: a small load that is moved from an empty moment into a crowded one does not keep its duration. Before a stall of the slowest core is priced, read the same stage on the other cores; where they end alike without it, its removal buys little. A gap that is inferred as span minus a sum of durations is not idle until a row names what was waited for.

## What was unexpected of the hardware

- A load of 65 KB issued by ScalarE at 3.72 us sent its first packet after 8 us, with SyncE's queue served all the while, and landed after 8.5 us; with SyncE held back it took 3.0 to 3.4.
- The granted clock fell to 0.66 from 10 to 15 us, where TensorE worked 0.47 us of the 5, and was 0.57 from 15 to 19, where it worked 3.97 of 4. It stayed at 1.00 with TensorE working 4.35 of 5, for the same late gains.
- Values in stretches of 8 products take 0.59 us each and in one of 16 take 1.02, with no idle row between: small stages placed apart cost TensorE time that no wait shows.
